# Attention stage of a macaron block: row maxima half a batch ahead of the scores, all four query and key parts written to the DRAM buffer and read back 32 rows at a time

## What was changed

- A constant LAG of half a batch: the maxima run 16 pairs ahead of the scores. The first 16 pairs of maxima and the last 16 pairs of scores run alone, and 240 pairs of each run side by side (before: 32, 32 and 224). In a step the score now comes ahead of the maximum.
- The maxima go in four quarters a batch. ScalarE negates them, and they go from SBUF into the query operand in one transfer each half of the partitions, without DRAM.
- Each part of queries and keys is written in two transfers of 64 partitions, and the parts that are used twice are written twice: 16 transfers a batch of 128 KB (before: 5 of 256 KB). The read has 4 transfers of 32 rows for half a batch (before: 8 of 16 rows), beside the 2 for a row of zeros.
- Products, write and read belong to the batch after the current one, and the step numbers are all new. The copy of V goes from VectorE to ScalarE.
- VectorE's longer chains (router choice, positions, gates, statistics, combine) are cut into pieces that stand at separate steps. GpSimd's scatter and roots come ahead of its rotary sums.

```diff
-    M_B, V, XT, Q, QR, K, KR = 1, 3, 7, 11, 15, 19, 23
-    NORM = (27, 29, 32, 35)
-    M_A, BACK, PROJECT = 38, 41, 45
-    TAKE, COMBINE, STATISTICS, NORMALISE = 1, 41, 45, 53
-    ROUTE_STATISTICS, ROUTE_NORMALISE, ROUTE_XT, LOGITS, COUNT, EXPONENT = 50, 57, 59, 62, 25, 5
+    LAG = PAIRS // 2
+    QUARTER = PAIRS // 4
+    COUNT, NORM, BACK, PROJECT, V, ROUTE_XT, LOGITS = 1, (7, 10, 13, 16), 21, 24, 28, 38, 41
+    XT, Q, QR, K, KR = 45, 48, 51, 56, 59
+    TURN = (54, 4, 19, 35)
+    POSITIONS, GATES, CHOICE = (2, 4, 6), (9, 12, 15), (42, 44, 46, 47, 50, 53, 54)
+    ROUTE_STATISTICS, ROUTE_NORMALISE, EXPONENT = (27, 29), 33, 5
+    TAKE, COMBINE, STATISTICS, NORMALISE = 1, (18, 20, 22, 23), (30, 32), 36
...
-        SPILLS, EXPANDS = 5 * 16, 10 * 16
+        spilled = nc.dram_tensor(f"{name}_spilled", [2, 2, 2, PARTS, DH, SLOTS, T], F32).ap()
+        SPILLS, EXPANDS = 16 * 16, 6 * 16
...
+        def maximum_in(t, n):
+
+            now, nxt = t.after(0), t.after(1)
+            if nxt and nxt.u == 0:
+                return (nxt, n) if n < LAG else None
+            if n < LAG:
+                return (now, n + LAG) if now else None
+            return (nxt, n - LAG) if nxt else None
...
-                        for part, source in enumerate((hi[n], lo[n], hi[n])[:2 + n]):
-                            sp.dma_start(spilled[at.par, n, :, part].rearrange("a d s t -> a (d s) t"),
-                                         source[:].bitcast(F32)).then_inc(spill_done[at.par], 16)
+                        parts = (hi[n], lo[n], lo[n], hi[n]) if n else (hi[n], lo[n], hi[n], lo[n])
+                        for part, source in enumerate(parts):
+                            for par in range(2):
+                                sp.dma_start(spilled[at.par, n, par, part].rearrange("d s t -> (d s) t"),
+                                             source[64 * par:64 * par + 64, :].bitcast(F32)).then_inc(spill_done[at.par], 16)
...
-                            for pair in range(2):
-                                to = 64 * par + 2 * DH * pair
-                                start = pair if n else 0
-                                sp.dma_start(wide[at.par][to:to + 2 * DH, slots, :].bitcast(F32),
-                                             spilled[at.par, n, par, start:start + 2, :, slots, :]
-                                             .rearrange("l d s t -> (l d) s t")).then_inc(expanded[at.par][half], 16)
+                            sp.dma_start(wide[at.par][64 * par:64 * par + MAX_ROW, slots, :].bitcast(F32),
+                                         spilled[at.par, n, par, :, :, slots, :].rearrange("l d s t -> (l d) s t")
+                                         ).then_inc(expanded[at.par][half], 16)
...
-                        if nxt and k % 2:
-                            score_for_max(nxt, k // 2)
                         if now and k % 2:
                             score(now, k // 2)
+                        if (of := maximum_in(t, k // 2)) and k % 2:
+                            score_for_max(*of)
...
+                        for q in range(4):
+                            at = now if q else nxt
+                            if at and k == TURN[q] + 1:
+                                act.wait_ge(m_turned, at.u * 4 + q + 1)
+
+                                act.wait_ge(m_placed[1 - at.par][q], 32 * (at.pair + at.par))
+                                nc.scalar.activation(neg_max[q][:], misc_ps[0:16, 0:P], ACT.Copy,
+                                                     scale=-1.0).then_inc(m_negated, 1)
```

More of the change, by code:

```diff
@@ L59, in statistics, with gather_statistics @@
     def statistics(self, dve, at):
-        nc, u, pair, par = self.nc, at.u, at.pair, at.par
+        self.gather_statistics(dve, at)
+        self.aggregate(dve, at)
+    def gather_statistics(self, dve, at):
+        nc, par = self.nc, at.par
         self.wait_for_x(dve, at)
@@ L65, in statistics, with aggregate @@
         last.then_inc(self.stats_done, 1)
+    def aggregate(self, dve, at):
+        nc, u, par = self.nc, at.u, at.par
         dve.wait_ge(self.stats_done, u + 1)
@@ L732, in heads_stage @@
         vx = [sb(f"vx{k}", [P, NT, H, 32]) for k in range(2)]
-        row_max = sb("row_max", [P, 2, 2, HALF, NT])
-        neg_max = [sb(f"neg_max{k}", [32, P], F32R) for k in range(2)]
+        row_max = sb("row_max", [P, 4, 2, 2, NT])
+        neg_max = [sb(f"neg_max{q}", [16, P], F32R) for q in range(4)]
         prob = [sb(f"prob{k}", [P, 2, T]) for k in range(4)]
@@ L754, in heads_stage @@
         expanded = [[sem(f"expanded{k}{half}") for half in range(2)] for k in range(2)]
-        m_placed = [[sem(f"m_placed{k}{half}") for half in range(2)] for k in range(2)]
+        m_placed = [[sem(f"m_placed{k}{q}") for q in range(4)] for k in range(2)]
         kept = [sem(f"kept{k}") for k in range(2)]
@@ L786, in wait_for_ring @@
                 return
-            if before < PAIRS:
+            if before < ALONE:
                 pe.wait_ge(row_max_done, before + 1)
[L789 to L794, removed]
+            elif before < ALONE + 2 * LAST:
+                i, second = divmod(before - ALONE, 2)
+                if second == 0:
+                    pe.wait_ge(exp_done, i + 1)
+                else:
+                    pe.wait_ge(row_max_done, ALONE + i + 1)
             else:
-                pe.wait_ge(row_max_done, (u + 1) * PAIRS + place // 2 + 1)
+                pe.wait_ge(exp_done, before - ALONE - LAST + 1)
         with nc.Block(no_gpsimd_drain=True) as block:
@@ L847, in iteration @@
                 def iteration(t):
-                    if at := t.after(4):
-                        norm.load(sp, at)
-                        norm.fetch(sp, at)
+                    if at := t.after(1):
+                        spill(at)
+                    if at := t.after(0):
+                        place_max(at, 1)
+                    if at := t.after(1):
+                        sp.wait_ge(spill_done[at.par], SPILLS * (at.pair + 1))
+                        if prev := t.after(-1):
+                            sp.wait_ge(score_done, (prev.u + 1) * PAIRS)
+                        expand(at, 0)
+                    if at := t.after(0):
+                        place_max(at, 2)
+                    if at := t.after(1):
+                        expand(at, 1)
+                    if at := t.after(-1):
+                        sp.wait_ge(y_done[at.par], at.pair + 1)
+                        sp.dma_start(dst_v[at.u], y[at.par][:]).then_inc(y_stored[at.par], 16)
                     if at := t.after(0):
@@ L855, in iteration @@
                         sp.dma_start(res[at.par][:], src_v[at.u]).then_inc(res_loaded[at.par], 16)
[L856 to L872, removed]
+                        place_max(at, 3)
+                    if at := t.after(4):
+                        norm.load(sp, at)
+                        norm.fetch(sp, at)
                     if at := t.after(3):
@@ L884, in iteration @@
                 def iteration(t):
+                    if at := t.after(-2):
+                        router.scatter(pool, at)
+                    if at := t.after(-1):
+                        y_norm.root(pool, at)
+                    if at := t.after(3):
+                        norm.root(pool, at)
                     if at := t.after(0):
@@ L955, in score_for_max, with turn_max @@
                     last.then_inc(max_done, 1)
-                def turn_max(at, half):
-                    pe.wait_ge(row_max_done, at.u * PAIRS + (half + 1) * PAIRS // 2)
-                    nc.tensor.transpose(misc_ps[0:32, 0:P], row_max[:, half].rearrange("p a s i -> p (a s i)"),
+                def turn_max(at, q):
+                    pe.wait_ge(row_max_done, at.u * PAIRS + (q + 1) * QUARTER)
+                    nc.tensor.transpose(misc_ps[0:16, 0:P], row_max[:, q].rearrange("p a s i -> p (a s i)"),
                                         const["ident"][:]).then_inc(m_turned, 1)
@@ L984, in iteration @@
[L984 to L1002, removed]
@@ new lines, in iteration @@
+                        if past and k == COUNT:
+                            if nxt:
+                                pe.wait_ge(sin_done, (nxt.u + 1) * 2)
+                            elif now:
+                                pe.wait_ge(m_negated, now.u * 4 + 1)
+                            router.count(pe, past)
+                        if now and k == TURN[1]:
+                            if past:
+                                pe.wait_ge(router.count_done, past.u + 1)
+                            else:
+                                pe.wait_ge(sin_done, (nxt.u + 1) * 2)
+                            pe.wait_ge(m_negated, now.u * 4 + 1)
+                            turn_max(now, 1)
@@ L1034, in iteration @@
                             last.then_inc(turned, 1)
-                        if nxt and k == M_A:
+                        if now and k == TURN[2]:
                             if prev:
```

(169 more changed lines are left out.)

150 lines of the change are left out of this document (59 added, 91 removed).

## The computation

```python
x = x + 0.5 * _L0_ffn_ref(_layernorm(x), ...)    # top 2 of 8 experts
x = x + _L0_attn_ref(_layernorm(x), w_qkv, w_out, b_out)
x = x + 0.5 * _L0_ffn_ref(_layernorm(x), ...)    # the same experts again
...
def _L0_attn_ref(x, w_qkv, w_out, b_out):
    q, k, v = heads of x @ w_qkv                  # 16 heads of 8
    q = q * cos + _rotate_half(q) * sin
    k = k * cos + _rotate_half(k) * sin
    scores = jnp.einsum('bhqd,bhkd->bhqk', q, k) / math.sqrt(8)
    probs = jax.nn.softmax(scores, axis=-1)
    out = jnp.einsum('bhqk,bhkd->bhqd', probs, v)
    return out @ w_out + b_out
```

## The kernel as it stood

| | before |
|---|---|
| time, median of 3 | 1264.18 us (1261.8 to 1265.92) |
| profiled execution: time, span | 1264.35 us, 1262.6 us |
| mean granted TensorE clock | 0.882 |
| busy: PE, DVE, ACT, POOL | 876.7, 820.5, 571.5, 404.5 us |
| row maxima on VectorE (L1140) | 256 times 1219 ns, 308.5 to 809.0 us of the span |
| exponentials on ScalarE (L1076) | 256 times 1024 ns |

### Profiler output for the unedited kernel

The page is one execution under the profiler, slowest core; times in us unless marked ns, Lnnn a source line. Parts: engine busy times, 40 slices in busy tenths (PEclk is TensorE's granted clock), DMA queues, the critical chain, the costliest instruction groups (busy, mean ns, idle before and its releaser), DMA issues. The chain is left out here.

```text
span 1262.6 us, 19652 instructions
## 1 busy us (share of the span) xinstructions
PE 876.7 (69%) x5056; PEld 497.1 (39%) x5057; DVE 820.5 (65%) x2290; ACT 571.5 (45%) x1045; POOL 404.5 (32%) x457
## 2 busy tenths in 40 slices
PE   2221999422558798878797978784399926759957
PEld 1121888301122233333333333223288813436634
DVE  5555666642948688979787868524566638647655
ACT  0002555630026565656564646671355515525546
POOL 4675566320102020404040402022666621111123
PEclk9999999755759898989898989995599967879979
DMA  9412333216160617262626251000233223212034
GB/s 220 71 49 74 91 89 89 80 56 109 47 118 35 119 38 125 50 126 51 107 45 102 51 94 29 19 26 26 68 94 87 81 94 109 74 43 66 27 91 117
DMA packets 115670, 97.40 MB, mean 77 GB/s; under 512 B 19184, under 2 KB 103152, under 8 KB 113520
## 3 DMA queue, kind: packets, MB, share of 16 engines
q1 hardware_dynamic: 106896, 78.45, 27.6%
q0 software_dynamic: 8704, 18.11, 5.1%
HBM read 54.76 MB, written 41.48 MB: 76 GB/s over the span
## 5 line engine op out<-in xcount | busy, mean ns | idle before, releaser
L1140 DVE TENSOR_REDUCE heads_row_max<-heads_ring_ps 128x2 f32<-128x1024 f32 x256 | 307.0, 1219 | 113.5 <-PE heads_ring_ps L952 87.0
L1076 ACT ACTIVATE heads_prob<-heads_ring_ps 128x1024 f32<-128x1024 f32 x256 | 260.9, 1024 | 221.5 <-PE heads_ring_ps L933 219.4
L952 PE MATMUL heads_ring_ps<-heads_kx,heads_qx 64*128 64x512 f32 x512 | 131.2, 513 | 73.9 <-DMA heads_qx<-heads_kx 61.4
L933 PE MATMUL heads_ring_ps<-heads_qx,heads_kx 64*128 64x512 f32 x512 | 118.1, 465 | 59.8 <-DVE heads_row_max L1140 46.2
L921 PE MATMUL heads_value_ps<-heads_prob,heads_vx 128*32 128x512 f32 x1024 | 145.7, 643 | 9.5 <-ACT heads_prob L1076 9.3
L952 PEld LDWEIGHTS heads_ring_ps<-heads_kx,heads_qx 64*128 64x128 f32 x512 | 50.9, 197 | 208.1 <-issue 152.5
L1306 POOL DMA_INDIRECT moe_b_sorted_x<-route_xn,route_at_now x64 | 66.9, 1045 | 85.9 <-DVE route_at_now L1427 55.9
L933 PEld LDWEIGHTS heads_ring_ps<-heads_qx,heads_kx 64*128 64x128 f32 x512 | 50.0, 195 | 110.9 <-DVE heads_row_max L1140 78.8
L1700 POOL DMA_INDIRECT moe_a_sorted_y<-moe_a_expert_y,moe_a_expert_place x72 | 69.1, 959 | 49.0 <-issue 29.6
L1700 POOL DMA_INDIRECT moe_b_sorted_y<-moe_b_expert_y,moe_b_expert_place x72 | 69.2, 961 | 43.3 <-issue 31.1
L1306 POOL DMA_INDIRECT moe_a_sorted_x<-route_xn,route_at_now x64 | 65.9, 1030 | 32.1 <-issue 24.5
(11 more groups left out here) (309 smaller groups left out, 1882.4 us busy)
## 6 DMA issues: line engine op xcount, KB each, us to landing
heads_qx<-heads_spilled SPq DMA_DIRECT2D x64, 128.0 KB, 4.2
heads_kx<-heads_spilled SPq DMA_DIRECT2D x64, 128.0 KB, 6.2
heads_spilled<-heads_hi SPq DMA_DIRECT2D x24, 256.0 KB
moe_a_expert_x<-moe_a_sorted_x SPq DMA_DIRECT2D x72, 66.0 KB
moe_b_expert_x<-moe_b_sorted_x SPq DMA_DIRECT2D x72, 66.0 KB
heads_result<-moe_a_sorted_y SPq DMA_DIRECT2D x8, 512.0 KB, 6.5
heads_spilled<-heads_lo SPq DMA_DIRECT2D x16, 256.0 KB
ffn_a_result<-moe_b_sorted_y SPq DMA_DIRECT2D x8, 512.0 KB, 4.4
```

Of the source, the lines that this page charges most:

```text
L933: last = nc.tensor.matmul(ring_ps[score_turn(at, n) % 3][:, low, :], rows(kx[at.par], head)[:, c * P:(c + 1) * P], rows(qx[at.par], head), ...
L952: last = nc.tensor.matmul(ring_ps[max_turn(at, n) % 3][:, low, :], rows(qx[at.par], head)[:, tile * P:(tile + 1) * P], rows(kx[at.par], he ...
L1076: nc.scalar.activation(prob[n % 4][:], ring_ps[score_turn(now, n) % 3][:], ACT.Exp, scale=float(DH) ** -0.5).then_inc(exp_done, 1)
L1140: nc.vector.tensor_reduce(row_max[:, half, :, slot % HALF, tile], ring_ps[max_turn(nxt, n) % 3][:], AX_X, ALU.max).then_inc(row_max_done, 1)
```

## Forecast, written ahead of the run

TensorE and VectorE were taken as nearly full where maxima and scores run side by side. Savings of 12 (paired steps), 22 (front), 20 (end) and 12 us (first write) sum to 66, so 1198 us, 1168 to 1232 in 8 cases of 10.

## Timing with the edit

The kernel now needs 4.2% less time.

The kernel after takes 1210.01 us (median of 4, 1207.38 to 1214.02), the kernel before 1263.27 us beside it: a ratio of 0.9579, 95% interval 0.9546 to 0.9612. It is 53 us faster. The profiled execution after took 1214.02 us with a span of 1212.2 us.

What follows compares the result with a forecast made beforehand.

Steps and rivals of the forecast that it cites:

- The sum: Whole kernel: savings in paired steps, before them, at the end and in the first wait total 66 us, giving 1198 us.
- the paired step: Middle, maxima and scores side by side: 1.80 us instead of about 1.98; 240 take 432 us instead of 444, 12 less.
- the start: First wait of 30.10 us, holding one write of queries and keys: faster in transfers of 64 plain rows, about 12 us.
- the front: First batch before the second's maxima start: 57.1 us becomes 35, 16 maxima plus about 15 us of products, 22 less.
- the end: End of the attention stage: 16 scores fewer run alone, at 25 us for 20, so 20 us less.
- The waits for the two transfers: In the middle: 11.1 us for reads of queries and keys and 11.0 us for placing maxima, mostly taken away.
- cutting VectorE's chains: In paired steps: cutting up VectorE's clumps removes part of the 45.5 us in which scores wait for maxima.
- The way to be wrong: Maxima placements behind 16 writes: 32 quarters each 1.2 us late, step still 1.98, cost 38 us; kernel about 1280 us.

## Afterwards

### Why the prediction was right, and for partly other reasons

The main cause of the 53 us is the form of the write of queries and keys to DRAM. Before, each part went out in one transfer whose view has 2 x 64 rows, at 51 GB/s; in two transfers of 64 rows it goes at 146 GB/s with this edit alone and at 193 in the kernel after. This edit alone, in the kernel before, took it from 1263.33 to 1225.15 us, 38 of the 53. The second cause is the order within a paired step: the kernel before with the whole change of write and read took 1220.86 us, and with the score ahead of the maximum besides 1204.33. The half batch of lead, which the change is built around, gave nothing that the runs show: 1204.33 us without it, and 1210.01 with it and all that came with it (quarters without DRAM, cut chains, new step numbers). No run has the half batch by itself.

The 51 GB/s go with a share of the DMA engines' time of 0.13, about 2 of 16. The Trainium skill, "DMA: Bandwidth & Descriptors", section "Why a DMA increments its semaphore by 16 and not by 1", says that a transfer is spread over the largest number of engines up to 16 that divides the slowest dimension of both access patterns, which for a dimension of 2 is two engines. The trace agrees: 0.13 for the view of 2 x 64, and 0.83 for transfers of 64 rows.

- **The sum.** Forecast were 1198 us, 1168 to 1232; measured 1210. The miss of 12 us is almost all in one term, the paired step; the misses of the start, the front and the end nearly cancel. That the sum came so near is in part luck: the front had the right size with half of its cause left out.
- **The paired step, put at 1.80 us, so 12 us less for all of them.** This is the term that was mis-sized: 1.86 us, and 1.1 us more for all of them (443.4 to 444.5). The waits for the two transfers did go, as forecast. But the prediction expected the rest from cutting VectorE's chains, and that step failed: with the chains joined again the kernel after took 1214.72 us, the same within the intervals, and its scores waited 9.0 us for maxima against 6.8. The order of score and maximum, which the prediction did not weigh, did the work: with the order of before, the kernel after took 1228.16 us and its scores waited 48.8 us for maxima again. In a ring of three buffers with two users, the second user's turn waits for what the first put there one step before. With the score first, that wait is for an exponential of 1.02 us, not for a reduction of 1.22 us. It remains a wait: 29.5 us in the middle of the kernel after. Nor did TensorE wait less in all. In the kernel with the write and read changed, the new order made the stretch of paired steps 13.9 us shorter; TensorE's idle time in it stayed (60.9 and 60.0 us), and its busy time for the same 2203 matmuls fell from 368.5 to 355.5, with a mean granted clock of 0.98 instead of 0.95 in the middle. That the shorter waits for the ring (0.8 us at the longest instead of 2.3) are what kept the clock up is not shown.
- **The front, 22 us less, for 16 maxima that no longer run alone.** Measured 22.8, but only about half is the half batch. With the new form of the write alone the part from the first maximum to the first paired step fell from 57.1 to 44.9 us, since VectorE's gap of 12.82 us ahead of the first paired step was the second batch's read, held up by the slow write; it shrank to 0.62 us. The shorter lead, with the step numbers that go with it, gave the other 10.6.
- **The start, 12 us less for a faster write ahead of the first maximum.** Measured 14.4. The write and read take 20 us less; 5.7 us were lost again, for the most part because the products of the first batch now come behind the second batch's normalisation.
- **The end, 20 us less for 16 scores that no longer run alone.** Measured 15.6. The forecast took the 1.25 us of a score alone from a stretch at the full clock; after, the scores alone ran from 780 us on at a granted clock of 0.51, the lower of the two levels, behind two waits of TensorE (0.56 and 1.45 us) and little work between them, with 1.94 us for a set of eight value matmuls instead of 1.06.
- **The way to be wrong, maxima that reach the query operand late, behind more writes in the queue.** It named the right place: with the slow write put back into the kernel after, each batch waited some 25 us for the second quarter of the maxima behind the write, and the kernel took 1439.21 us. With the fast write the quarters came in time.
- **What the half batch is worth.** It replaces 16 steps of maxima alone and 16 of scores alone by 16 paired steps. Against the kernel with only the transfers and the order changed, the front and the end got 10.6 and 14.1 us shorter, and the 16 paired steps cost 29.0. TensorE was busy for 88% and VectorE for 85% of the paired stretch, so little could be hidden. The prediction's own terms (about 10 of the front's 22 us, 20 at the end, less 16 x 1.80) would have said the same, had they been set against each other apart from the write. That the medians differ by 6 us against the half batch is not settled: the intervals of the two ratios (0.9502 to 0.9550, 0.9546 to 0.9612) touch, and the clock at the end has a share in it: two scores there took 3.78 us in the kernel after, at the lower level, and 2.62 without the half batch, at the full clock. For the ten scores from 784 to 803 us that is an estimate of 6 us, as much as the medians differ by.

### What to carry to other kernels

A stretch in which the queue is never idle but the DMA share stays near 0.13 is likely a transfer on few engines: look at the outermost dimension of its views, and cut it so that the rows lead; what stands behind it in the same queue gets faster with it. Where two streams share a small ring, try both orders within a step (here worth 16 to 18 us), look at what the tightest turn waits for, and read the granted clock beside the waits: the gain can be in faster matmuls and not in fewer waits. Before a pipeline's lead is shortened, set the steps saved alone against the paired steps added: with both engines over 80% busy, as here, overlap was worth little.

### What the runs showed of the hardware

- Reading the same bytes by transfers into 16 rows and by half as many into 32 rows kept the DMA engines busy all the time in both cases (shares of 1.08 and 1.03), yet moved 133 and 222 GB/s, each measured with the fast write in the kernel's old schedule. The Trainium skill, "SBUF — State Buffer", section "Door 1: The DMA port swizzle", has the bandwidth depend on how many of the memory's ports the partitions reach; by its table partitions 0 to 15 reach four ports and 0 to 31 eight. The rows agree in direction; that it is the ports and not the size or number of the transfers is not shown, and several transfers were in flight at once. In time it was 4 us, within the intervals.
- Issuing gets slow behind a slow transfer: the last write of a batch held the queue for 5.71 us at its issue in the kernel before, where two fast ones take 1.24 in the kernel after.
- Which of two streams came first in a step went with a different granted clock. With the maximum first its mean was 0.95 in the middle of the stage, with the score first 0.98; over the span it was 0.894 to 0.899 and 0.904 to 0.907 in all runs of the two kernels.
